# Order of the exponentials and of the value product within an attention unit, and half the buffer between them

## The diff under test

Within a unit the exponentials now go key tile by key tile: a slot takes one key tile of all four heads. The value product of a key tile then follows one slot later, in the same unit, and only the last of a unit's four falls into the first slot of the next. `probs` holds one unit and not two. ScalarE waits in each slot for the value product that read this part of `probs` in the unit before. The copy of `value_bank`, the transposes and the division come about a unit earlier, at shifted tiles (the copy after the fourth tile of a unit's first slot, the transposes at the third tile of the second slot), and the waits of jobs that share their PSUM banks are renumbered. In the first unit three value products are added, after the last unit three fewer are left, and the order in which the first weights of the experts are loaded is changed. The routing and the expert slots stay as they are.

```diff
-        probs = store[:, 2:4, :].rearrange("p u (h t q) -> p u h t q", h=UNIT_HEADS, t=TILES)
+        probs = store[:, 2, :].rearrange("p (t h q) -> p t h q", h=UNIT_HEADS, t=TILES)
...
-            sp.wait_ge(s_pv, UNITS - 1)
+            for e in range(4, 8):
+                sp_weights(sp, w1, w1t, e)
+            sp.wait_ge(s_pv, 4 * UNITS)
             for e in range(4):
-                sp_weights(sp, w1, w1t, e)
-            sp.wait_ge(s_pv, UNITS)
-            for e in range(4, 8):
                 sp_weights(sp, w1, w1t, e)
...
         def pe_keyed(pe, tile_no, i, par, group):
 
-            head, t = 4 * group + i // TILES, i % TILES
+            t, head = i // UNIT_HEADS, 4 * group + i % UNIT_HEADS
             wait(pe, s_exp, tile_no - 1)
...
-        def pe_values_sum(t, k, par, group):
+        def pe_values_sum(t, par, group):
...
-                                        probs[:, k, j, t, :], start=(t == 0), stop=(t == TILES - 1),
+                                        probs[:, t, j, :], start=(t == 0), stop=(t == TILES - 1),
                                         tile_position=(0, 32 * j))
-            return last
+            last.then_inc(s_pv, 1)
...
-            w_par, w_group = (par, g - 1) if g else (1 - par, 3)
+            w_par, w_group = (par, g) if j else (par, g - 1) if g else (1 - par, 3)
...
-                if c == VALUES_AT and not (first and g == 0):
-                    if j == 0:
-                        wait(pe, s_outT, u - 1)
-                    done = pe_values_sum(j, (g + 1) % 2, w_par, w_group)
-                    if j == TILES - 1:
-                        done.then_inc(s_pv, 1)
+                if c == VALUES_AT and not (first and s == 0):
+                    if j == 1:
+                        wait(pe, s_outT, u)
+                    pe_values_sum((j - 1) % TILES, w_par, w_group)
...
-            if at == (1, 0) and not first:
-                wait(pe, s_attn, 4 * b - 2)
-                pe_out_job(pe, 4 * b - 2, 1)
+            if at == (1, 2) and not first:
+                pe.wait_ge(s_attn, 4 * b - 1)
+                pe_out_job(pe, 4 * b - 1, 1)
...
-            if at == (2, 1) and not last:
+            if at == (2, 2) and not last:
...
-            if at == (14, 1) and not first:
-                pe.wait_ge(s_attn, 4 * b + 2)
+            if at == (14, 2) and not first:
+                pe.wait_ge(s_attn, 4 * b + 3)
                 pe_feats_t(1)
...
-            pe.wait_ge(s_attn, UNITS - 2)
-            pe_out_job(pe, UNITS - 2, 1)
             pe.wait_ge(s_exp, 16 * UNITS)
-            for t in range(TILES):
-                done = pe_values_sum(t, 1, 1, 3)
-            done.then_inc(s_pv, 1)
+            pe_values_sum(TILES - 1, 1, 3)
...
-            if j == 0:
-                wait(act, s_pv, u - 1)
+            if not (first and g == 0):
+                wait_alone(act, s_pv, 4 * u + j - 3, s_passed)
...
-                nc.scalar.activation(probs[:, g % 2, j, c, :], keyed_bank[i % 2][:], ACT.Exp).then_inc(s_exp, 1)
+                nc.scalar.activation(probs[:, j, c, :], keyed_bank[i % 2][:], ACT.Exp).then_inc(s_exp, 1)
...
-            if s % 4 == 0 and c == 0 and not (first and s < 8):
-                act_out(act, 4 * b + s // 4 - 2)
+            if s % 4 == 0 and c == 3 and not (first and s < 4):
+                act_out(act, 4 * b + s // 4 - 1)
...
-                if at in ((14, 0), (14, 2)):
-                    act_feats_t(act, b - 1, c // 2)
+                if at in ((14, 0), (14, 3)):
+                    act_feats_t(act, b - 1, int(c == 3))
...
-            if s % 4 == 1 and not (first and s < 8):
-                bank = int(s != 9)
-                if c == 2:
-                    dve_inv(dve, 4 * b + s // 4 - 2, bank)
-                if c == 3:
...
+            if not (first and s < 4):
+                w, bank = 4 * b + s // 4 - 1, int(s // 4 != 2)
+                if s % 4 == 1 and c == 3:
+                    dve_inv(dve, w, bank)
+                if s % 4 == 2 and c == 0:
```

More of the change, by code:

```diff
@@ L359, in sp_batch @@
             if last:
-                sp.wait_ge(s_pv, 4 * b)
+                sp.wait_ge(s_pv, 16 * b)
                 sp.dma_start(cent_all, cent.partition_broadcast(P)).then_inc(s_par, 16)
@@ L544, in pe_jobs @@
                 else:
-                    pe.wait_ge(s_attn, 4 * b - 1)
+                    pe.wait_ge(s_attn, 4 * b)
                 pe_normed_t(1)
@@ L562, in pe_jobs @@
                 pe_max_job(pe, b, 2, 0)
-            if at == (5, 0) and not first:
+            if at == (5, 2):
                 if last:
-                    pe.wait_ge(s_attn, 4 * b - 1)
+                    pe.wait_ge(s_attn, 4 * b)
                 else:
                     pe.wait_ge(s_rest, 4 * (b + 1) + 2)
-                pe_out_job(pe, 4 * b - 1, 1)
+                pe_out_job(pe, 4 * b, 1)
             if at == (6, 0) and not last:
@@ L574, in pe_jobs @@
             if at == (6, 2) and not last:
[L575 to L578, removed]
+                pe.wait_ge(s_attn, 4 * b + 1)
                 pe_project(1, wk, 1, (0,))
@@ L588, in pe_jobs @@
                 if last:
-                    pe.wait_ge(s_attn, 4 * b)
+                    pe.wait_ge(s_attn, 4 * b + 1)
                 else:
@@ L592, in pe_jobs @@
                 pe_max_job(pe, b, 3, 1)
-            if at == (9, 0):
+            if at == (9, 2):
                 if last:
@@ L597, in pe_jobs @@
                     pe.wait_ge(s_v, 2 * (b + 1) + 1)
-                pe_out_job(pe, 4 * b, 0)
+                pe_out_job(pe, 4 * b + 1, 0)
             if at == (10, 0) and not last:
@@ L604, in pe_jobs @@
             if at == (12, 2) and not last:
-                pe.wait_ge(s_attn, 4 * b + 1)
+                pe.wait_ge(s_attn, 4 * b + 2)
                 pe_max_job(pe, b + 1, 0, 0)
-            if at == (13, 0):
+            if at == (13, 2):
                 if last:
@@ L611, in pe_jobs @@
                     pe.wait_ge(s_v, 2 * (b + 1) + 2)
-                pe_out_job(pe, 4 * b + 1, 1)
+                pe_out_job(pe, 4 * b + 2, 1)
             if at == (13, 3) and not first:
@@ L790, in act_values @@
             if pair == 0:
-                wait(act, s_pv, 4 * (b - 1) if not isinstance(b, int) else max(0, 4 * (b - 1)))
+                wait(act, s_pv, 16 * (b - 1) if not isinstance(b, int) else max(0, 16 * (b - 1)))
             src = misc[bank][:].rearrange("p (t h d) -> p t h d", t=2, d=HEAD)
@@ L796, in act_out @@
         def act_out(act, w):
-            act.wait_ge(s_pv, w + 1)
+            act.wait_ge(s_pv, 4 * (w + 1))
             nc.scalar.activation(outT[:], value_bank[:], ACT.Copy).then_inc(s_outT, 1)
@@ L912, in _ @@
                 act_slot(act, 7, 1, s, last=True)
-            act_out(act, UNITS - 2)
             act.wait_ge(s_out_ps, UNITS - 1)
@@ L1019, in dve_between @@
                     dve_max_rest(dve, v, k, bank)
-            if s % 4 == 1 and not (first and s < 8):
-                bank = int(s != 9)
-                if c == 2:
-                    dve_inv(dve, 4 * b + s // 4 - 2, bank)
-                if c == 3:
-                    w_par, w_group = (1 - par, 2 + s // 4) if s < 8 else (par, s // 4 - 2)
-                    dve_attn(dve, 4 * b + s // 4 - 2, bank, w_par, w_group)
+            if not (first and s < 4):
[3 more added lines that the diff above has]
+                if s % 4 == 2 and c == 0:
+                    w_par, w_group = (1 - par, 3) if s < 4 else (par, s // 4 - 1)
+                    dve_attn(dve, w, bank, w_par, w_group)
             if at in REST_AT and not last:
@@ L1235, in _ @@
                     dve_slot(dve, b, b % 2, s, last=(b == 7))
[L1236 to L1239, removed]
+            dve.wait_ge(s_attn, UNITS - 1)
+            dve_inv(dve, UNITS - 1, 0)
+            dve_attn(dve, UNITS - 1, 0, 1, 3)
             dve.wait_ge(s_attn, UNITS)
```

## What the kernel has to compute

```python
def block(x, Wq, Wk, Wv, ...):              # x: 8 x 512 x 256, 16 heads of 16
    x = x + layernorm(attention(layernorm(x), Wq, Wk, Wv))
    x = x + layernorm(experts(layernorm(x), centroids, gamma, beta, W1, b1, W2, b2))
    return x

# attention
scores = einsum('bhqd,bhkd->bhqk', q, k) / sqrt(16)
weights = softmax(scores, axis=-1)          # 8 batches x 16 heads x 512 x 512
out = einsum('bhqk,bhkd->bhqd', weights, v)

# experts: each token goes to the one of 8 whose centroid scores highest
expert = argmax(feats @ centroids.T, axis=1)
y = x + relu(h @ W1[e].T + b1[e]) @ W2[e].T + b2[e]      # h = layernorm(x) * gamma[e] + beta[e]
out = alpha * y + (1 - alpha) * feats                     # alpha = sigmoid(feats . centroid)
```

## Where the time went without the edit

| what | value |
|---|---|
| median of 3 runs | 930.63 us (925.94 to 932.29) |
| the profiled execution | 930.1 us, its span 928.3 us |
| mean granted TensorE clock | 0.945 |
| PE busy | 824.3 us, 89% of the span |
| DVE busy | 649.8 us, 70% |
| ACT busy | 499.2 us, 54% |
| POOL busy | 349.7 us, 38% |
| PE in the chain that ended last | 49% |

### Its profile

One profiled execution on the slowest core, in us unless ns is written; L12 is line 12 of the kernel. 1 busy time (PEld: TensorE's weight loads), 2 busy tenths in 40 slices (PEclk: granted clock), 3 DMA queues, 4 the chain that ended last, 5 costly groups with the idle time before them and its releaser, 6 DMA issues.

```text
span 928.3 us, 16764 instructions
## 1 busy us (share of the span) xinstructions
PE 824.3 (89%) x4714; PEld 467.7 (50%) x4715; DVE 649.8 (70%) x1639; ACT 499.2 (54%) x1141; POOL 349.7 (38%) x521
## 2 busy tenths in 40 slices
PE   4599999999899999899999983349999999999994
PEld 2223333333333333333333221249988888888893
DVE  1487777977777877778778823746777777777773
ACT  2136767777667767667777682124444444444440
POOL 2122025413414425244253042034555555555542
PEclk9659999999999999999999997569999999999997
DMA  2604115123232241241242359521111111111110
GB/s 87 141 2 124 40 38 144 70 64 98 70 91 70 70 109 52 70 131 47 68 119 69 152 224 354 204 57 36 48 52 50 50 51 51 49 50 51 49 36 0
DMA packets 55395, 77.42 MB, mean 83 GB/s; under 512 B 11743, under 2 KB 45411, under 8 KB 53027
## 3 DMA queue, kind: packets, MB, share of 16 engines
q1 hardware_dynamic: 48617, 60.80, 20.8%
q0 software_dynamic: 4992, 14.43, 5.2%
q10 hardware_dynamic: 1728, 1.57, 0.8%
HBM read 38.63 MB, written 13.50 MB: 56 GB/s over the span
## 4 chain that ended last, share of the span: by engine, by line
PE 49%; DVE 14%; DMA 11%; issue 11%; ACT 5%; DVEq 4%; POOL 3%; SPq 1%; POOLq 0%; ACTq 0%
PE value_bank L483 11%; PE score_bank L469 10%; PE keyed_bank L476 10%; DMA out<-attn,index_now 9%; PE misc L424 5%; DVE row_max L990 5%; PE misc L433 3%; DVEq L302 3%; ACT store L822 2%; PE score_bank L644 2%; DMA store<-parts 2%; DVE scoreT L1127 1%; POOL slot_rstd L1366 1%; PE misc L443 1%; DVE slot_stats L1135 1%
## 5 line engine op out<-in xcount | busy, mean ns | idle before, releaser
L990 DVE TENSOR_REDUCE row_max<-score_bank 128x1 f32<-128x512 f32 x512 | 333.1, 681 | 109.3 <-PE score_bank L469 105.7
L822 ACT ACTIVATE store<-keyed_bank 128x512 f32<-128x512 f32 x512 | 291.7, 603 | 172.8 <-PE keyed_bank L476 166.2
L469 PE MATMUL score_bank<-store 96*128 96x512 bf16 x512 | 205.2, 403 | 15.8 <-DMA store<-parts 9.1
L476 PE MATMUL keyed_bank<-store 99*128 99x512 bf16 x512 | 197.3, 388 | 13.1 <-ACT store L822 11.6
L469 PEld LDWEIGHTS score_bank<-store 96*128 96x128 bf16 x512 | 50.4, 99 | 176.1 <-DVE row_max L990 127.2
L483 PE MATMUL value_bank<-store,values 128*32 128x512 f32 x1024 | 135.7, 604 | 0.1
L871 ACT ACTIVATE rows<-score_bank,params_now 128x128 f32<-128x128 f32 x236 | 67.3, 368 | 59.1 <-PE score_bank L644 59.1
L476 PEld LDWEIGHTS keyed_bank<-store 99*128 99x128 bf16 x512 | 49.9, 98 | 94.0 <-ACT store L822 73.7
L1304 POOL TENSOR_TENSOR parts<-rest,parts 128x512 bf16<-128x512 f32 x32 | 36.7, 1156 | 108.5 <-ACT parts L786 107.4
L653 PE MATMUL keyed_bank<-store,rows 128*128 x320 | 72.4, 379 | 0.0
L1356 POOL DMA_INDIRECT parts<-rows_dram,index_now x39 | 54.7, 1402 | 41.6 <-DVE index_now L1120 38.6
(11 more groups left out here) (144 smaller groups left out, 1208.8 us busy)
## 6 DMA issues: line engine op xcount, KB each, us to landing
store<-parts SPq DMA_DIRECT2D x180, 128.0 KB, 2.4
rows_dram<-rows SPq DMA_DIRECT2D x8, 1024.0 KB, 4.7
store<-w2t SPq DMA_DIRECT2D x8, 1024.0 KB, 6.7
store<-w1t SPq DMA_DIRECT2D x8, 1024.0 KB, 14.4
x_in<-x SPq DMA_DIRECT2D x8, 512.0 KB, 4.1
x_res<-x SPq DMA_DIRECT2D x8, 512.0 KB, 3.6
store<-parts ACTq DMA_DIRECT2D x12, 128.0 KB, 4.4
store<-max_parts SPq DMA_DIRECT2D x96, 4.0 KB, 1.7
```

The source lines that it names most:

```text
L469: nc.tensor.matmul(score_bank[bank][:], QS[0:STACK, par, head, t * P:(t + 1) * P], KS[0:STACK, par, head, :], start=True, stop=True).then_ ...
L476: nc.tensor.matmul(keyed_bank[i % 2][:], KS[0:FULL, par, head, t * P:(t + 1) * P], QS[0:FULL, par, head, :], start=True, stop=True).then_i ...
L822: nc.scalar.activation(probs[:, g % 2, j, c, :], keyed_bank[i % 2][:], ACT.Exp).then_inc(s_exp, 1)
L990: nc.vector.reduce_max(row_max[:, k, i:i + 1], score_bank[score_place(i)[0]][:], AX).then_inc(s_rowmax, 1)
```

## Forecast, written ahead of the run

The prediction took TensorE to set the pace up to about 560 us, and summed 930.6 - 3.8 (end) + 2 (first unit) - 4.5 (copy wait) + 2 (later copy, bunched jobs) to about 926 us, 8 in 10 between 917 and 936.

## Timing with the edit

Slower: a run takes 3.6% more time than it did.

The changed kernel took 961.85 us (median of 4 runs, 959.35 to 964.83), the kernel before 928.77 us beside it: a ratio of 1.0356, 95% interval 1.0305 to 1.0406. It is slower by 33 us, where 926 us were forecast. The profiled execution has a span of 957.5 us and a mean granted clock of 0.948, so the mean clock (0.945 before) isn't the reason.

A forecast was written before the change was run, and what follows sets the result against it.

The forecast's parts named there:

- TensorE's chain of matmuls sets the pace: From batch 0 to about 560 us, TensorE sets the pace; a late slot without extra jobs takes 3.1 us.
- the order costs nothing: In the attention, the number of matmuls and exponentials stays; only order and waits move, with no cost counted for order.
- ScalarE's new wait per slot: In each attention slot, the new wait falls into ScalarE's idle time, 0.94 us per slot waiting for a keyed tile.
- The gain at the end: After the last unit's last exponential, one value product is left, so the last copy starts about 3.8 us sooner.
- The gain of 4.5 us in the middle: In each unit's first slot, the value product's wait for the copy goes; half of 9.0 us counted as gain.
- The loss from the later copy and the bunched jobs: In each unit, a delayed exponential and transposes beside the value product starve VectorE and ScalarE longer: 2 us lost.
- strongest way to the other side: Bunched transposes and later copy cost a further 0.4 us in 31 units, 12 us; 4.5 us not regained: 943 us.
- The later feature jobs: At a batch's end, the feature copy comes one exponential later, ahead of expert scores: up to 0.6 us in seven batches.
- The first unit: Unit 0 carries three value products in its slots where it had none: 2 us of their 3.2 us lost.

## Looking back

### Why the prediction was wrong

The main cause of the 33 us is where two fixed jobs of each unit now stand: ScalarE's copy of the value bank (0.6 us) lies between two exponentials behind the value product, and TensorE's four transposes (0.6 us) come after the keyed matmul that waits for the delayed exponential, right ahead of the next value product. Together they lengthen the stretch from the value product in a unit's first slot to the next one by 0.72 to 0.79 us, about 23 us in 31 units; two other shifted jobs of each batch make 8.3 us more. With the transposes and the two other shifted jobs back at their old tiles and the copy one tile earlier, the kernel took 934.27 us, and with the copy also cut to 32 of 512 columns, which leaves out most of the attention's result, 928.33 us; the changed kernel took 961.85 us and the kernel before about 929 us.

- **That TensorE's chain of matmuls sets the pace, and that the order costs nothing, was right.** Key tile order alone, on the kernel before, gave a ratio of 1.001 (0.9993 to 1.0026), and slots without a moved job kept their times to 0.01 us. ScalarE's new wait per slot was free as well: in a plain slot ScalarE still stands idle 0.94 us for a keyed tile, as before.

- **The gain at the end was right.** The prediction had 3.8 us for three value products and a set of transposes less behind the last exponential; the traces give 3.79 us.

- **The gain of 4.5 us in the middle was wrong.** It was half of a row of the trace: TensorE's weight load for the value product waited 9.0 us, in 30 times, for the copy. In the changed kernel this wait is gone, and the stretches between two value products that end at it got shorter by 0.06, 0.06, 0.00 and 0.09 us, 0.21 us in a batch or 1.7 us in eight. The wait had been covered: just ahead of the product TensorE transposed the row maxima (0.27 us, from 433.19 to 433.46), so that the product could hardly have begun sooner than at 433.40. Before, its weight load stood idle 0.33 us and the copy ended that (433.40); in the changed kernel the load in the same place stands idle 0.33 us too (524.07), and the profile shows nothing that it waited for. A wait counts only by how long its engine would otherwise have had nothing else in the way.

- **The loss from the later copy and the bunched jobs was the step that failed.** The prediction named both and priced them, with a later feature copy, at 2 us together; its strongest way to the other side had a further 0.4 us in each unit, 12 us. Measured were 0.72 to 0.79 us between the value product in the first slot of a unit and the next one, 3.0 us in a batch, about 23 us in 31 units. In a unit in which ScalarE has no other job there, 0.40 us of it go when the copy is cut from 0.59 to 0.19 us, and 0.35 us remain. What was missed is that TensorE is only two keyed tiles ahead of ScalarE. ScalarE takes about 0.5 us for a tile in a row of them; a copy in that row arrives at TensorE undiminished two tiles later (0.40 us cut from the copy took 0.40 us from that stretch). Before, TensorE did its transposes in just that time: they stood behind the second keyed matmul after the value product, and while they ran ScalarE emptied the banks. Placed after the wait, they are added to it.

- **The later feature jobs were undersized too.** The prediction had up to 0.6 us in each of seven batches and let it vanish in the 2 us. The second half of the feature transposes and their copy, and the second transposes of the normalised input, each one tile later, cost about 0.2, 0.2 and 0.8 us in three intervals of a batch. Putting them back gave 8.3 us. Their place is the same kind of place: the feature copy stood behind one exponential more, and the expert scores waited for it:

```profile
533.71 0.60 ACT L812 ACTIVATE store<-keyed_bank 128x512 f32<-128x512 f32 x1 [1.02 <-PE keyed_bank L475]
...
534.20 0.59 ACT L792 ACTIVATE normedT<-misc 128x512 f32<-128x512 f32 x1
...
534.85 0.64 PE L454 MATMUL misc<-normedT,centT 128*32 128x128 f32 x16 [0.74 <-ACT normedT L792]
```

  (timeline of the changed kernel, start of slot 15: exponential, feature copy, and TensorE idle 0.74 us until it is done).

- **The first unit was undersized.** Its three added value products were priced at 2 of their 3.2 us. From the first keyed product to the first value product of unit 1 the changed kernel took 22.52 us and the kernel before 19.02 us: 3.5 us more (2.7 to 3.6 us in the traces of the six kernels that have these products). One of the three ran with the clock still down (a granted clock of 0.55 from 62 to 66 us) and took 1.93 us:

```profile
58.21 0.63 PE L476 MATMUL keyed_bank<-store 99*128 99x512 bf16 x1
...
77.23 1.06 PE L483 MATMUL value_bank<-store,values 128*32 128x512 f32 x8
```

```profile
55.25 0.63 PE L475 MATMUL keyed_bank<-store 99*128 99x512 bf16 x1
...
62.30 1.93 PE L482 MATMUL value_bank<-store,values 128*32 128x512 f32 x8
...
77.77 1.06 PE L482 MATMUL value_bank<-store,values 128*32 128x512 f32 x8
```

  (timelines of TensorE, first the kernel before and then the changed one). The starts at 77.23 and 77.77 us alone hide this, since the attention of the changed kernel began 3.0 us earlier in its trace.

- **An expectation of the experiments missed as well.** The copy one tile earlier was to gain 15 us and gained 4.9, since ScalarE's 1.00 us of idle time behind the value product is free only in a unit in which it has no other job at those tiles. In the units with such jobs the two add up. In the kernel with the other jobs at their old tiles, which stays 5 us behind the kernel before, this is worth 5.9 us: so much less it took when the copy was cut. What the first unit costs more there goes against the gain at the end.

How much of the 33 us is the copy and how much the transposes has no single answer, since the transposes stand behind the matmul that the copy delays, and no run moved them back with the copy left in its place: cutting the copy in the changed kernel gave 14.0 us; moving the transposes, with the copy one tile earlier, gave 14.4 us; and putting back the shifted feature and input jobs gave 8.3 us. The copy's exact old place is not open to it in the new order, since there it would come ahead of the last product of its unit.

Behind the jobs' cost lies that engines take their work in order. In the Trainium skill, "PSUM — Partial Sum Buffer", section "Engine vs sequencer instructions", the queues of ScalarE, VectorE and GpSimd are strictly first in, first out, and matmuls start and complete in program order. The trace agrees: in a unit of the changed kernel the fifth exponential starts only behind the copy, at 526.68 us, though its keyed matmul had started at 525.74, and the transposes start only behind the waiting keyed matmul, at 527.57.

For the length of the copy, the Trainium skill, "ScalarE: Activation LUTs", section "What ACT_TABLE_LOAD costs", has 186 ns plus 0.833 ns per element, and an overlap of about 93 ns back to back. An estimate by that page gives 0.61 us for 512 columns and 0.21 us for 32; the traces have 0.59 and 0.19 us, so they agree within 0.02 us. With the overlap the long copy would hold back what follows by 0.52 us by that page; the next exponential starts 0.47 us after it.

### What to carry to other kernels

Where two engines pass tiles through two banks, a small job is not priced by its length but by its place: the same 0.6 us copy and 0.6 us transposes were covered in one place and cost 0.75 us per unit in another, and four transposes moved back behind the matmuls that fill the banks gave 14.4 us. Before work is reordered, write down for each job what the other engine does meanwhile; a job of the leading engine belongs right behind the matmuls that filled the banks, not behind the one that waits for a bank. A wait in a list is worth only what remains when one asks what else would have held the engine at that moment: of 9.0 us of waits that were removed, 1.7 us came back. And before two traces are compared by a start time, check that both began the stretch at the same time.
